# Loading an expert's given weights a second time and rounding them again, in place of storing their high parts

## The diff under test

The first feed-forward stores no high parts, and `wparts` holds the low parts alone. The second feed-forward loads the given weights of each expert (three loads of 256 KB) where it loaded the high part (one of 768 KB), to the same places and at the same points of the queue. ScalarE rounds each in place, one 128 x 1536 copy an expert, after the step that `ROUND_AT` names, and TensorE waits for the 16 roundings before the routed blocks.

```diff
@@ -594,6 +594,7 @@
     BEHIND = NC - 3 if pre is None else NC - 2
 
     R0 = 7 if pre is None else 0
+    RAWS = 5
 
 
 
@@ -680,7 +681,7 @@
         rUp, rTx, rTh, rY = bank[0:2], bank[2], bank[3], bank[4:6]
 
         if exact:
-            ew_in = m.sem("ew_in")
+            ew_in = m.sems("ew_in", RAWS)
             out_full = m.sem("out_full")
             res_done = m.sem("res_done")
             t2_full = m.sem("t2_full")
@@ -690,10 +691,8 @@
             rows_in = m.sem("rows_in")
             rows_turned = m.sem("rows_turned")
             raw_in = m.sems("raw_in", 7)
-            hi_made = m.sem("hi_made")
             lo_made = m.sem("lo_made")
             lo_st = m.sems("lo_st", 7)
-            hi_st = m.sem("hi_st")
             a_w_in = m.sem("a_w_in")
             y_scaled = m.sem("y_scaled")
             a_st = m.sem("a_st")
@@ -708,6 +707,7 @@
             p_hi = m.sem("p_hi")
             p_lo = m.sem("p_lo")
             mask_made = m.sem("mask_made")
+        hi_made = m.sem("hi_made")
         logit_in = m.sem("logit_in")
         rawx_ld = m.sem("rawx_ld")
         x_hi = m.sem("x_hi")
@@ -798,6 +798,10 @@
             return ewf[:, at:at + EW], whi[:, at:at + EW]
 
 
+        RAW_ORDER = [0, 1, 7, 8, 9, 2, 3, 4, 5, 6] + list(range(10, E))
+        ROUND_AT = {0: 8, 1: 9, 7: 10, 8: 11, 9: 12, 2: 15, 3: 16, 4: 18, 5: 19, 6: 20,
+                    10: 27, 11: 28, 12: 29, 13: 30, 14: 38, 15: 39}
+
         SCALE_AT = [3, 4, 5, 7, 8, 9, 10, 12]
 
         def U(c):
@@ -839,33 +843,33 @@
                 load_res(0, U(0))
                 load_res(1, U(1))
 
-            def load_high(e):
-                sp.dma_start(whi[:, e * EW:(e + 1) * EW].bitcast(F32), dram.wparts[e * P:(e + 1) * P, 0:EW]
-                             ).then_inc(ew_in, 16)
-
-            def load_expert(e):
-                if used_before(e):
-                    sp.wait_ge(lo_st[PLACE[e]], 16 * used_before(e))
-                to, _ = place(e)
+            def load_raw(e, to, sem):
                 w12 = to[:, 0:W12].rearrange("p (k n) -> p k n", k=KD)
                 w3 = to[:, W12:].rearrange("p (k n) -> p k n", k=KR)
                 for dst, src in ((w12[:, :, 0:RH], dram.routed_w1), (w12[:, :, RH:], dram.routed_w2),
                                  (w3, dram.routed_w3)):
-                    sp.dma_start(dst, src[e].rearrange("(k p) n -> p k n", p=P)).then_inc(raw_in[PLACE[e]], 16)
+                    sp.dma_start(dst, src[e].rearrange("(k p) n -> p k n", p=P)).then_inc(sem, 16)
+
+            def load_high(e):
+                n = RAW_ORDER.index(e)
+                if n >= RAWS:
+                    sp.wait_ge(ew_in[n % RAWS], 48 * (n // RAWS))
+                load_raw(e, ewf[:, e * EW:(e + 1) * EW], ew_in[n % RAWS])
+
+            def load_expert(e):
+                if used_before(e):
+                    sp.wait_ge(lo_st[PLACE[e]], 16 * used_before(e))
+                load_raw(e, place(e)[0], raw_in[PLACE[e]])
 
             def store_low(e):
                 sp.wait_ge(lo_made, 2 * e + 2)
                 sp.sem_inc(g.held, 1)
                 _, lo = place(e)
-                sp.dma_start(dram.wparts[e * P:(e + 1) * P, EW:], lo.bitcast(F32)).then_inc(lo_st[PLACE[e]], 16)
-
-            def store_high(e):
-                sp.dma_start(dram.wparts[e * P:(e + 1) * P, 0:EW], whi[:, e * EW:(e + 1) * EW].bitcast(F32)
-                             ).then_inc(hi_st, 16)
+                sp.dma_start(dram.wparts[e * P:(e + 1) * P, :], lo.bitcast(F32)).then_inc(lo_st[PLACE[e]], 16)
 
             def load_low(e):
                 s = 3 * e % RING
-                sp.dma_start(ring[:, s * EW:(s + 1) * EW].bitcast(F32), dram.wparts[e * P:(e + 1) * P, EW:]
+                sp.dma_start(ring[:, s * EW:(s + 1) * EW].bitcast(F32), dram.wparts[e * P:(e + 1) * P, :]
                              ).then_inc(lo_ld[s], 16)
 
             def low_in(e):
@@ -973,29 +977,17 @@
                 load_expert(13)
                 store(3, U(3))
                 store_low(9)
-                store_high(0)
                 next_res(5)
                 store_low(10)
-                store_high(1)
-                store_high(2)
                 next_x(6)
                 store_low(11)
-                store_high(3)
-                store_high(4)
                 store_low(12)
-                store_high(5)
                 sp.wait_ge(all_scat, 1)
                 load_expert(14)
-                store_high(6)
                 store_low(13)
-                store_high(7)
                 store(4, U(4))
-                store_high(8)
-                store_high(9)
                 store_low(14)
                 load_expert(15)
-                for e in range(10, 13):
-                    store_high(e)
 
             sp.wait_ge(x_lo, BEHIND + 1)
             sp.wait_ge(all_scat, 1)
@@ -1031,11 +1023,7 @@
                 sp.wait_ge(dn_done, end)
                 load_low(e)
                 low_in(e - 1)
-                if not exact and 9 <= e < 12:
-                    store_high(E - 3 + e - 9)
             low_in(E - 1)
-            if not exact:
-                sp.wait_ge(hi_st, 16 * E)
             sp.wait_ge(tx_done, NB + 4)
             load_x(BEHIND + 1)
             for i in range(NC - BEHIND):
@@ -1268,6 +1256,13 @@
                 nc.scalar.copy(whi[:, e * EW + half * EP:e * EW + (half + 1) * EP], raw[:, half * EP:(half + 1) * EP]
                                ).then_inc(hi_made, 1)
 
+            def round_high(e):
+
+                n = RAW_ORDER.index(e)
+                act.wait_ge(ew_in[n % RAWS], 48 * (n // RAWS + 1))
+                at = slice(e * EW, (e + 1) * EW)
+                nc.scalar.copy(whi[:, at], ewf[:, at]).then_inc(hi_made, 2)
+
             def chunk(c, c2, u, fresh, last):
                 for j in range(z.JS):
                     n = c * z.JS + j
@@ -1285,6 +1280,9 @@
                         high_part(PART_AT.index(n), 1)
                     if exact:
                         end(n)
+                        for e in range(E):
+                            if ROUND_AT[e] == n:
+                                round_high(e)
                     if not exact and n >= BEHIND * z.JS:
                         ahead(n - BEHIND * z.JS)
                     if j == 2 and not last:
@@ -1884,10 +1882,7 @@
             pe.wait_ge(h_done, BEHIND * z.JS + 1)
             turn_x(0, 0)
             down(BEHIND - 1, z.JS - 1, False)
-            if exact:
-                pe.wait_ge(ew_in, 16 * E)
-            else:
-                pe.wait_ge(hi_made, 2 * E)
+            pe.wait_ge(hi_made, 2 * E)
             steps(pe, step, True)
             pe.wait_ge(xT_lo, NB)
             pe.wait_ge(hT_lo, NB)
@@ -1942,7 +1937,7 @@
     d.wv = nc.dram_tensor("values_in_parts", [P, 2 * z.KD * z.D], F32).ap()
     d.sh = nc.dram_tensor("x_plus_shared", [z.T, z.D], F32).ap()
 
-    d.wparts = nc.dram_tensor("weights_in_parts", [z.E * P, 2 * (z.KD * 2 * z.RH + z.KR * z.D)], F32).ap()
+    d.wparts = nc.dram_tensor("weights_low_parts", [z.E * P, z.KD * 2 * z.RH + z.KR * z.D], F32).ap()
     d.xs = nc.dram_tensor("rows_by_slot", [z.NB * P, z.D], F32).ap()
 
     d.yk = nc.dram_tensor("outputs_by_choice", [(z.NT * TOPK + z.NB) * P, z.D], F32).ap()
```

## The program it belongs to

```python
x = x + 0.5 * ffn(layernorm(x))
x = x + attention(layernorm(x))
x = x + 0.5 * ffn(layernorm(x))          # x: 8 x 512 rows of 256, float32

def swiglu(x, w1, w2, w3):
    return silu(x @ w1) * (x @ w2) @ w3

def ffn(x):                              # shared: 256 -> 1024 -> 256
    shared = swiglu(x, shared_w1, shared_w2, shared_w3)
    scores = sigmoid(x @ router_w)       # 16 experts
    top = top_k(scores + expert_bias, 2)
    out = sum(gate[e] * swiglu(x, routed_w1[e], routed_w2[e], routed_w3[e])
              for e in range(16))        # routed: 256 -> 256 -> 256
    return shared + out
```

## Baseline

| | before |
|---|---|
| time, median of 3 | 1487.82 us |
| the profiled execution's own time, and its span | 1496.7 us, 1494.6 us |
| TensorE matmul (PE) busy | 1430.4 us, 96% |
| VectorE (DVE) busy | 956.9 us, 64% |
| ScalarE (ACT) busy | 661.6 us, 44% |
| moved by DMA | 284.75 MB, 191 GB/s |
| stores of high and low parts | 30 seen, 768.0 KB each |
| loads of high parts by the second feed-forward | 16, 768.0 KB each |
| mean granted TensorE clock | 0.981 |

### Its profile

One profiled execution on the slowest core, in us unless ns is written; L12 is line 12 of the kernel. 1 busy time (PEld: TensorE's weight loads), 2 busy tenths in 40 slices (PEclk: granted clock), 3 DMA queues, 4 the chain that ended last, 5 costly groups with the idle time before them and its releaser, 6 DMA issues. The chain is left out here.

```text
span 1494.6 us, 28676 instructions
## 1 busy us (share of the span) xinstructions
PE 1430.4 (96%) x8806; PEld 1169.2 (78%) x8840; DVE 956.9 (64%) x2045; ACT 661.6 (44%) x1347; POOL 585.1 (39%) x832
## 2 busy tenths in 40 slices
PE   5999999999989989999999999989999999999998
PEld 2688888888878876677777777568888788888887
DVE  5678865565545668776676767546776456555566
ACT  4534444334333444665665565553222333433332
POOL 6538820233323124464465454411388233333100
PEclk9999999999999999999999999879999999999999
DMA  9988998534386846354654555445464634365941
GB/s 346 331 330 275 334 339 339 177 105 143 106 313 205 304 130 155 97 132 129 147 126 125 127 129 139 147 154 220 148 243 152 216 106 145 104 208 198 313 128 56
DMA packets 175479, 284.75 MB, mean 191 GB/s; under 512 B 20708, under 2 KB 124644, under 8 KB 175092
## 3 DMA queue, kind: packets, MB, share of 16 engines
q1 hardware_dynamic: 133588, 205.26, 43.5%
q0 software_dynamic: 19104, 56.64, 10.4%
q10 hardware_dynamic: 22656, 21.11, 4.8%
HBM read 143.16 MB, written 109.84 MB: 169 GB/s over the span
## 5 line engine op out<-in xcount | busy, mean ns | idle before, releaser
L1720 PE MATMUL f_bank<-f_xparts,f_sw 128*128 128x512 f32 x1536 | 375.3, 394 | 3.3 <-DVEq L1650 2.3
L1720 PEld LDWEIGHTS f_bank<-f_xparts,f_sw 128*128 128x128 f32 x1536 | 282.6, 190 | 58.3 <-DVEq L1650 3.3
L1162 POOL DMA_INDIRECT outputs_by_choice<-f_yr,f_home x160 | 154.0, 962 | 368.2 <-DVE f_yr L1674 315.7
L2447 DVE TENSOR_REDUCE at_mx<-at_ps 128x2 f32<-128x512 f32 (+2 forms) x352 | 212.9, 632 | 91.5 <-PE at_ps L2583 78.8
L2332 ACT ACTIVATE at_pT<-at_ps 128x512 f32<-128x512 f32 (+1 forms) x352 | 190.4, 560 | 72.1 <-PE at_ps L2605 65.7
L2260 POOL TENSOR_SCALAR_AFFINE_SELECT at_pT<-at_pT 128x128 f32<-128x128 f32 (+2 forms) x352 | 123.9, 359 | 207.0 <-ACT at_pT L2332 202.1
L1120 POOL DMA_INDIRECT rows_by_slot<-f_xq,slot x128 | 143.9, 1124 | 123.8 <-issue 72.3
L1663 DVE TENSOR_TENSOR f_sil<-f_sil,f_bank 128x256 f32<-128x256 f32 x160 | 67.5, 422 | 163.8 <-ACT f_sil L1303 157.9
L1283 ACT CAST f_hparts<-f_hid 128x512 fp32r<-128x512 f32 x128 | 79.4, 620 | 207.1 <-DVE f_hid L1554 175.6
L1554 DVE TENSOR_TENSOR f_hid<-f_sil,f_bank 128x512 f32<-128x512 f32 x128 | 87.7, 686 | 124.5 <-PE f_bank L1720 93.8
L1734 PE MATMUL f_bank<-f_sw,f_hparts 128*128 128x256 f32 x1024 | 146.4, 285 | 2.2 <-ACT f_hparts L1283 1.8
(11 more groups left out here) (266 smaller groups left out, 2579.7 us busy)
## 6 DMA issues: line engine op xcount, KB each, us to landing
f_ring<-weights_in_parts SPq DMA_DIRECT2D x32, 768.0 KB
weights_in_parts<-fa_whi SPq DMA_DIRECT2D x30, 768.0 KB, 8.6
f_rawx<-rows_by_slot ACTq DMA_DIRECT2D x152, 128.0 KB
at_whi<-weights_in_parts SPq DMA_DIRECT2D x16, 768.0 KB
fa_ew<-in_L_ffn_routed_w_dram SPq DMA_DIRECT2D x42, 256.0 KB, 3.9
rows_by_slot<-zero POOLq DMA_DIRECT2D x10, 1024.0 KB, 22.4
f_xq<-xn_rows POOLq DMA_DIRECT2D x32, 256.0 KB
fa_ew<-outputs_by_choice SPq DMA_DIRECT2D x8, 1024.0 KB, 8.4
```

Of the source, the lines that this page charges most:

```text
L1162: nc.gpsimd.indirect_dma_start(dram.yk, bass.IndirectOffsetOnAxis(ap=home[:, i:i + 1], axis=0), yr[:, i % 4, :], None).then_inc(y_st[i % 4 ...
L1720: ins = pe.matmul(ps[j % 2][:, :], sw12[:, wp, k, w, j * P:(j + 1) * P], xparts[:, u, xp, k, :], start=(i == 0), stop=(i == 3 * KD - 1))
L2447: v.tensor_reduce(own, ps1[i % RING1][:, 0:heads * w].rearrange("p (j a x) -> p j a x", a=min(heads, 2), x=w), AX.X, ALU.max).then_inc(mx_ ...
```

## Expected

TensorE, busy 96% of the span, was taken as the bound, so only its waits could change the time. The sum was 1487.8 - 3.6 + 0.8 = 1485.0 us, between 1480 and 1490.5.

## Timing with the edit

Change in run time: -0.38%.

The kernel now takes 1485.12 us (median of 22 runs, 1481.49 to 1492.67), and the kernel before, in as many runs, 1490.90 us (1486.04 to 1498.77): a ratio of 0.9962, 95% interval 0.9950 to 0.9973, about 5.7 us faster. The three runs of before that stood first had a median of 1487.82 us, 3 us under that of the 22.

What follows compares the result with a forecast made beforehand.

Steps and rivals of the forecast that it cites:

- Where the gain lies: First feed-forward's routed blocks: TensorE stands 5.3 us in three waits for the ring of low parts, about 1.7 would remain.
- the term of 3.6 us: First feed-forward's routed blocks: without the three late stores, ring waits fall from 5.3 to about 1.7 us, gaining 3.6 us.
- The removed stores bring no gain in the shared steps: First feed-forward's shared steps: no gain, as TensorE hardly waits there, however full the DMA engines are.
- The charge of 0.8 us: Second feed-forward: roundings of experts 14 and 15 push the first routed block 1 to 2 us, partly hidden; 0.8 us charged.
- The feared way to a slower kernel: Second feed-forward: late loads of experts 14, 15 put both roundings on the path, 3.2 us, plus late scatter; about 1492 us.

## Review

### Why the prediction named the right cause and half of its size

The changed kernel takes 5.7 us less than the kernel before (1485.12 and 1490.90 us, a ratio of 0.9962). The main cause is that three stores of 768 KB no longer run among the last loads of the ring that brings the low parts to the first feed-forward's routed blocks. With these three stores alone put back into the changed kernel, this stage went from 207.6 and 208.0 us up to 211.6 us, and the ratio to the kernel before from 0.9963 to 0.9987; the intervals of the two ratios overlap. With six stores in their place the stage took 218.1 us and the ratio was 1.0026 (1.0007 to 1.0044), clear of the changed kernel's 0.9944 to 0.9981. None, three and six of them cost the stage 0, some 4 and some 10 us, and nothing else in it was changed. One trace blurs this: with only the thirteen early stores put back, and none of the three, the stage took 209.9 us, so up to 2 us of it can come without them.

- **Where the gain lies was right.** The forecast put it on TensorE's 5.3 us of waiting for the ring in that stage and expected 1.7 us to be left. The trace after shows 1.9 us, a second one 2.3 us. The slowest of the ring's ten loads there took 5.9 to 6.6 us to land in four traces without the three stores, 8.2 to 8.8 us in three traces with them, and 11.9 us with six. The median hardly shows it (4.8 to 5.5 us, 5.6 to 6.0 and 5.6), since only three of the ten loads have stores beside them. TensorE's idle time in the stage was 2.7 to 3.6 us without the stores, 4.9 to 6.3 with three and 9.0 with six. The stores stand in the same queue as the ring's loads, and how much of this is the order in that queue and how much the shared DMA engines was not told apart. That transfers which different engines start run on the same 16 DMA engines and interleave is what the Trainium skill says (DMA: Bandwidth & Descriptors, Issuing engines are not separate DMA queues). The traces agree that a queue of its own is no protection: TensorE also waited for scattered rows, which ScalarE's queue loads, 1.3 us with the three stores put back and 1.7 us with six.
- **The failed step is the term of 3.6 us, which counted idle time alone.** The waits for the ring fell by 3.4 us, nearly as forecast, and so did the idle time, but the stage fell by 5.5 us. The other 2.1 us were TensorE's busy time, 206.95 to 204.87 us for the same matmuls. About 1.7 us of it is the clock: in the kernel before, it was at the lower of its two levels, 1.2 GHz, from 445 to 448 us, behind a wait of 2.17 us, and 0.83 in the mean of the 10 us around; in the changed kernel the stage's mean is 1.00. With six stores the busy time rose to 209.13 us, 4.3 of the 10.5 us. It is no fixed price. With only the second feed-forward changed, and the three stores still there, TensorE idled 5.9 us, the clock did not fall and the busy time was 205.84 us. With only the early stores put back, and none of the three, the clock fell behind one wait of 2.51 us and the busy time was 206.26 us. The Trainium skill describes the pattern in TensorE: Matmul & The Clock Gate, HAM oscillation: TensorE, kept waiting by a DMA, starts the next piece of work at half the clock. With six stores the trace agrees, with 1.22 us for two matmuls right behind a wait of 4.58 us and 0.73 us for such a pair later on.
- **"The removed stores bring no gain in the shared steps" was nearly right.** With the thirteen early stores alone put back the ratio went from 0.9963 to 0.9970, which is 1.0 us and not clear of the noise. Five traces without these stores show 209.8 to 210.5 us for that stage, and three with them 210.6 to 211.3. The kernel before's own trace shows 215.9 us, but its stall began before the first of these stores was issued, and no other trace with them has it. So the 11.5 us between the two profiled spans are about twice what the change is worth.
- **The charge of 0.8 us for the second feed-forward had about the right size, and not the cause that was named.** With its part of the change alone the kernel had a ratio of 1.0007 (0.9990 to 1.0024), a cost of 1.0 us that may be nothing. The forecast let the last two roundings push the first routed block. The rounding of 1536 columns took 1.48 us where 1.6 was estimated, but no trace shows TensorE waiting for one; ScalarE itself waited at most 0.8 us for a load. What grew was the wait for the scattered rows on entering the routed blocks: 0.8 and 1.5 us in the two traces that load high parts, 1.8 to 2.6 us in the seven that load the given weights. The wait for the ring behind it was shorter in most of these, so that the two together were 3.3 us before and 2.7 us after. The feared way to a slower kernel, both last roundings on the path and a late scatter, did not come: the loads of the last two experts were issued from 1154.23 us on and were used at 1160.40 and 1164.29, before the scattered rows were taken at 1166.35.
- **The time of 1485.0 us agrees with 1485.12 partly by luck.** It was reckoned as 2.8 us under a level of 1487.82 us from three runs; the level in 22 runs is 1490.90 us. The forecast gain of 2.8 us was half of the 5.7 us measured.

What stays open is some 1 us: the parts measured one by one, 3.6 us for the late stores, 1.0 for the early ones, 0.4 to 1.0 for the new layout in DRAM and 1.0 against it from the second feed-forward, make 4.0 to 4.6 us of the 5.5 us between 0.9963 and 1, and each of the ratios has an interval of about 2.5 to 3 us to either side. The layout in one piece changed nothing in the first feed-forward's routed blocks (207.6 us with either); the second's took 203.4 to 205.3 us with it and 205.2 to 206.8 us with the stride, and with the layout alone changed the kernel's time did not move (0.9997, 0.9977 to 1.0016).

### What to carry to other kernels

Look for the stage in which the limiting engine already waits for transfers, and count what else moves there: three stores out of sixteen held most of this gain, while thirteen in a stage with the DMA engines 90% busy cost about 1 us, as TensorE hardly waited for a transfer there. Price a wait of TensorE as the idle time and the slower matmuls behind it: here 3.4 us of idle time carried 2.1 us more, though in another trace with the same stores it carried about 1 us and no fall of the clock. Read the slowest load and not the median, when only a few loads have something beside them. And take the level of a kernel from many runs before a change of a few tenths of a per cent is judged; two single traces here differed by twice the true gain.

### What the runs showed of the hardware that was not expected

- A store slows more than the loads of its own queue. With three stores back, TensorE also waited 1.3 us for the scattered rows, which ScalarE's queue brings in pieces of 128 KB, and 1.7 us with six; the other traces with three show 1.4, 1.1 and none, and no trace without late stores shows this wait inside the stage.
- The clock answers to some short waits and not to others: a wait of 4.58 us was followed by matmuls at the lower clock, while in the second trace of the changed kernel the same stage had a wait of 2.31 us and a mean granted clock of 1.00. With the early stores alone put back one wait of 2.51 us was followed by a clock of 0.50, and in the kernel before no single wait of the stage was longer than 2.17 us, and it fell too. With the same three stores it fell in three traces (206.72 to 207.00 us busy) and not in the fourth (205.84 us).
- Three loads of 256 KB were no burden where one of 768 KB had been. The loads of given weights took 5.8 to 6.1 us to land in the median, and in each trace ScalarE was held up by them at most once in sixteen roundings, for 0.2 to 0.8 us. The loads of high parts, 768 KB each from a tensor of their own, took 8.1 us.
